# Block-sparse attention: a PSUM bank for each unit, three in turn, and the transposes moved behind the scores

### What does this kernel compute?

```python
q = (x @ Wq).reshape(b, s, H, DH).transpose(0, 2, 1, 3)   # k, v alike
kb, vb = k.reshape(b, H, nb, C, DH), v.reshape(b, H, nb, C, DH)
kc, vc = kb.mean(3), vb.mean(3)
sc = jnp.einsum('bhsd,bhnd->bhsn', q, kc) * scale
cmask = blk_end[None, :] <= t[:, None]
pc = msoftmax(sc, cmask[None, None])
oc = jnp.einsum('bhsn,bhnd->bhsd', pc, vc)                # compressed
sel_scores = jnp.where(not_own[None, None], pc, -1.0)
top_idx = jax.lax.top_k(sel_scores, NSEL - 1)[1]          # the best block
sk = jnp.take_along_axis(kb, idxf, axis=2)                # its keys, sv alike
...
o = g[..., 0:1] * oc + g[..., 1:2] * of + g[..., 2:3] * ow
```

### What does the change do?

The banks 0, 2 and 6 go round by unit: a unit keeps one bank for its scores, then its transposed differences, then its first hit. So the scores of unit k wait for the pick of unit k-3, and no longer for the differences of unit k-1. On PE the transposes of unit k-1 move from the end of the step to right behind the scores of unit k. On ACT the exponential and the hot key of unit k-1 move from the end of the step to ahead of the kept selection of unit k-3. The waits that guarded `ST` and `FI` go.

```diff
-        SC, FI, ST, PV = (st.bank[i] for i in (0, 2, 6, 7))
+        PV = st.bank[7]
+        UNIT_BANKS = [st.bank[i] for i in (0, 2, 6)]
...
+        def unit_bank(k):
+
+            return UNIT_BANKS[k % len(UNIT_BANKS)]
...
                     one, two, three = (behind(gi, k, lag) for lag in (1, 2, 3))
+                    if one:
+                        probabilities(*one)
+                        hot_keys(*one)
                     if three:
                         keep_selected(*three, 0)
...
                     if three:
                         keep_selected(*three, 1)
-                    if one:
-                        probabilities(*one)
-                        hot_keys(*one)
...
-                    if u0 + k:
-                        pe.wait_ge(m["below_ready"], u0 + k)
-                    ps = SC
+                    if u0 + k >= len(UNIT_BANKS):
+                        pe.wait_ge(m["pick_ready"], u0 + k - len(UNIT_BANKS) + 1)
+                    ps = unit_bank(k)
...
-                    if follows:
-                        pe.wait_ge(m["hot_ready"], u0 + k)
                     pe.wait_ge(m["below_ready"], u0 + k + 1)
...
                     pe.wait_ge(m["hot_ready"], u0 + k + 1)
-                    if follows:
-                        pe.wait_ge(m["pick_ready"], u0 + k)
...
                     if k < UNITS:
                         scores(gi, gi % GROUPS, k)
+                    if one:
+                        turn(*one)
                     if three:
                         gather(*three, 0)
                     if two:
                         compressed(*two)
-                        first_hit(*two, follows(two))
+                        first_hit(*two)
                     if three:
                         gather(*three, 1)
-                    if one:
-                        turn(*one, follows(one))
```

More of the change, by code:

```diff
@@ L945, in below_max @@
                         cols = slice(i * nk * P, (i + 1) * nk * P)
-                        last = nc.scalar.activation(below[k % 2][:, cols], SC[:, cols], ACT.Identity,
+                        last = nc.scalar.activation(below[k % 2][:, cols], unit_bank(k)[:, cols], ACT.Identity,
                                                     bias=c_sc[g][:, 0, j, head:head + 1], scale=-1.0)
@@ L953, in hot_keys @@
                         act.wait_ge(m["first_done"], gi * UNITS + k - 1)
-                    nc.scalar.activation(hot_t[k % 2][:], ST[:, :], ACT.Relu, bias=1.0, scale=-STEEP).then_inc(m["hot_ready"], 1)
+                    nc.scalar.activation(hot_t[k % 2][:], unit_bank(k)[:, :], ACT.Relu, bias=1.0, scale=-STEEP).then_inc(m["hot_ready"], 1)
                 def probabilities(gi, g, k):
@@ L960, in probabilities @@
                         act.wait_ge(m["cmp_done"], gi * UNITS + k - 1)
-                    nc.scalar.activation(prob_t[k % 2][:], ST[:, :], ACT.Exp, scale=-SCALE).then_inc(m["prob_ready"], 1)
+                    nc.scalar.activation(prob_t[k % 2][:], unit_bank(k)[:, :], ACT.Exp, scale=-SCALE).then_inc(m["prob_ready"], 1)
                 def pick_first(gi, g, k):
@@ L968, in pick_first @@
                         act.wait_ge(m["gathered"], gi * GATHERS + gathers(k - 2)[-1][0] + 1)
-                    nc.scalar.activation(pick[k % 2][:], FI[:, :], ACT.Relu).then_inc(m["pick_ready"], 1)
+                    nc.scalar.activation(pick[k % 2][:], unit_bank(k)[:, :], ACT.Relu).then_inc(m["pick_ready"], 1)
                 def keep_compressed(gi, g, k):
@@ L1130, in scores, with turn @@
                     last.then_inc(m["scored"], 1)
-                def turn(gi, g, k, follows):
+                def turn(gi, g, k):
                     u0 = gi * UNITS
                     head, tiles, nk = unit(k)
-                    w = len(tiles) * P
-                    if follows:
-                        pe.wait_ge(m["hot_ready"], u0 + k)
+                    w, ps = len(tiles) * P, unit_bank(k)
                     pe.wait_ge(m["below_ready"], u0 + k + 1)
@@ L1141, in turn, with first_hit @@
                         for i in range(len(tiles)):
-                            last = nc.tensor.transpose(ST[:, f * w + i * P:f * w + (i + 1) * P],
+                            last = nc.tensor.transpose(ps[:, f * w + i * P:f * w + (i + 1) * P],
                                                        below[k % 2][:, tile_cols(i * nk + f)], st.ident_f[:])
                     last.then_inc(m["turned"], 1)
-                def first_hit(gi, g, k, follows):
+                def first_hit(gi, g, k):
                     u0 = gi * UNITS
                     head, tiles, nk = unit(k)
-                    w = len(tiles) * P
+                    w, ps = len(tiles) * P, unit_bank(k)
                     pe.wait_ge(m["hot_ready"], u0 + k + 1)
-                    if follows:
-                        pe.wait_ge(m["pick_ready"], u0 + k)
                     src = hot_t[k % 2]
-                    last = mm(FI[:, 0:w * nk], st.first[:], src[:, 0:w * nk], start=True, stop=nk == 1)
+                    last = mm(ps[:, 0:w * nk], st.first[:], src[:, 0:w * nk], start=True, stop=nk == 1)
                     if nk == 2:
-                        last = mm(FI[:, w:2 * w], st.minus_ones[:], src[:, 0:w], start=False, stop=True)
+                        last = mm(ps[:, w:2 * w], st.minus_ones[:], src[:, 0:w], start=False, stop=True)
                     last.then_inc(m["first_done"], 1)
@@ L1198, in step @@
                     one, two, three = (behind(gi, k, lag) for lag in (1, 2, 3))
-                    follows = lambda u: gi > 0 or u[2] > 0
                     if k < UNITS:
                         scores(gi, gi % GROUPS, k)
+                    if one:
+                        turn(*one)
                     if three:
@@ L1347, in unit_max @@
                     dve.wait_ge(m["scored"], u0 + k + 1)
-                    sc = SC[:, :].rearrange("p (t n) -> p t n", t=T)
+                    sc = unit_bank(k)[:, :].rearrange("p (t n) -> p t n", t=T)
                     v.tensor_reduce(top, sc, X_AXIS, ALU.max).then_inc(m["max_ready"], 1)
```

### Where does the old version spend its time?

How to read it: one execution, slowest core, us unless ns; L and a number is a source line. 1 busy time by engine, 2 the same in 40 slices (tenths; PEclk the granted TensorE clock), 3 DMA queues, 4 the chain that set the end, 5 groups by cost and what they waited for, 6 DMA issues and landing times. The chain is left out here.

```text
span 1122.5 us, 20815 instructions; the slowest of 8 cores (1112.8 to 1122.5 us)
## 1 busy us (share of the span) xinstructions
PE 965.4 (86%) x6684; PEld 829.3 (74%) x6780; DVE 822.0 (73%) x1625; ACT 747.2 (67%) x2074; POOL 664.2 (59%) x811
## 2 busy tenths in 40 slices
PE   5479989989998989788987888899989888788698
PEld 4268878978887878778887778798878778744443
DVE  4455877787778778976787778777887788966544
ACT  3349686858685968567865877586859775643343
POOL 1242585958595858484866558685867686781000
PEclk9679897988798989889998999897989898988799
DMA  3034032203220422013300432042204220000000
GB/s 89 20 84 96 10 90 70 65 5 90 53 63 6 94 69 63 4 30 76 82 23 1 95 90 50 2 98 55 56 1 109 65 82 1 11 20 1 5 6 10
DMA packets 39482, 54.41 MB, mean 48 GB/s; under 512 B 11280, under 2 KB 29136, under 8 KB 39248
## 3 DMA queue, kind: packets, MB, share of 16 engines
q1 hardware_dynamic: 39216, 52.78, 20.2%
q10 hardware_dynamic: 160, 0.30, 0.1%
HBM read 5.85 MB, written 1.05 MB: 6 GB/s over the span
## 5 line engine op out<-in xcount | busy, mean ns | idle before, releaser
L1192 PE MATMUL bank<-kv_part,pick 128*128 128x256 f32 x1536 | 274.1, 318 | 5.6 <-DVE k_selected L1368 3.7
L1192 PEld LDWEIGHTS bank<-kv_part,pick 128*128 128x128 f32 x1536 | 223.2, 206 | 24.4 <-issue 8.7
L1171 PEld LDWEIGHTS bank<-v_block_mean,prob_t 128*128 128x128 f32 x1536 | 205.6, 207 | 0.0
L1171 PE MATMUL bank<-v_block_mean,prob_t 128*128 128x34 f32 x1536 | 205.5, 281 | 0.0
L946 ACT ACTIVATE below_max<-bank,c_scores 128x256 f32<-128x256 f32 x256 | 112.1, 511 | 111.2 <-DVE c_scores L1349 111.0
L443 POOL TENSOR_TENSOR v_prod<-v_sel,exps 128x512 f32<-128x512 f32 x128 | 134.5, 1051 | 52.5 <-DVE w_scores L1338 28.1
L1127 PE MATMUL bank<-k_stack,q_stack 128*128 128x128 f32 (+1 forms) x512 | 108.3, 318 | 65.0 <-ACT below_max L946 50.1
L870 ACT ACTIVATE v_sel<-bank 128x256 f32<-128x256 f32 x256 | 109.7, 429 | 79.9 <-PE bank L1192 77.7
L1349 DVE TENSOR_REDUCE c_scores<-bank 128x2 f32<-128x512 f32 (+1 forms) x192 | 131.8, 687 | 32.8 <-PE bank L1129 27.9
L1127 PEld LDWEIGHTS bank<-k_stack,q_stack 128*128 128x128 f32 x512 | 83.8, 210 | 97.4 <-issue 40.2
L804 POOL TENSOR_TENSOR v_prod<-tok_queries,tok_keys 128x256 f32<-128x256 f32 (+1 forms) x64 | 108.8, 1712 | 76.4 <-DVE exps L1408 65.6
(11 more groups left out here) (268 smaller groups left out, 1977.1 us busy)
## 6 DMA issues: line engine op xcount, KB each, us to landing
q_stack<-q_parts SPq DMA_DIRECT2D x256, 128.0 KB, 2.3
k_stack<-k_part SPq DMA_DIRECT2D x256, 32.0 KB, 1.9
prev_keys<-tok_keys SPq DMA_DIRECT2D x32, 63.5 KB
prev_values<-tok_values_gates SPq DMA_DIRECT2D x32, 63.5 KB
w_in<-attn_w SPq DMA_DIRECT2D x4, 396.0 KB, 3.4
q_parts<-moe_w SPq DMA_DIRECT2D x1, 1024.0 KB, 5.2
conv_w_raw<-conv_w SPq DMA_DIRECT2D x2, 288.0 KB, 5.1
tokens_dram<-tokens SPq DMA_DIRECT2D x2, 256.0 KB, 2.0
```

The lines of the kernel that those rows point to most:

```text
L1171: last = mm(PV[:, i * VW:(i + 1) * VW], prob_t[k % 2][:, tile_cols(f * len(tiles) + i)], vc[g][:, f, head, :], start=f == 0, stop=f == nk - 1)
L1192: last = mm(GA[n % 2][:, t * 2 * GD:(t + 1) * 2 * GD], pick[k % 2][:, tile_cols(f * len(tiles) + j - tiles[0])], cols, start=f == 0 and a ...
```

### What were the times without the change?

| what | value |
|---|---|
| median of 3 runs | 1120.78 us (1118.02 to 1126.32) |
| the profiled execution's own time | 1124.3 us |
| its span (slowest core; all cores) | 1122.5 us (1112.8 to 1122.5) |
| granted PE clock, mean of each core | 0.893 to 0.909 |
| busy PE, DVE, ACT, POOL | 965.4, 822.0, 747.2, 664.2 us |
| 200 to 400 us of the span: busy PE, DVE, ACT | 184.6, 158.1, 151.0 us |

### What was predicted before the run?

The prediction took PE as nearest to the limit in attention (busy 184.6 of 200 us). Longer waits of 38 us, less about 15 us given back, plus about 5 us, made 28 us more: 1149 us, range 1105 to 1185 us.

### Did it help?

Change in run time: +2.0%.

The kernel after took 1145.72 us (median of 4 runs, 1144.25 to 1149.28), against 1123.55 us for the kernel before (median of 4 runs, 1118.02 to 1127.63). The ratio is 1.0198, with a 95% interval of 1.0155 to 1.0241: it is slower. One execution of a later kernel (ACT's pick ahead of the differences, 1120.92 us) fell in a slower state of the chip, in which one die shows a lower granted clock, and it is left out of that kernel's time and ratio.

A forecast was written before the change was run, and what follows sets the result against it.

The forecast's parts named there:

- the new condition is met later than the old one: Scores on PE: ACT ends the pick 0.66 us after the differences, so the scores' new wait is met later.
- 57 waits grow by 0.66 us each, 38 us,: PE's waits ahead of the scores: each of the 57 grows by 0.66 us, 38 us in all.
- such steps: Steps which had little slack: estimated to add about 5 us.
- moving the exponential and the hot key gives back about 15 us: ACT's step: moving the exponential and hot key into idle time gives back about 15 us.
- the sum came to 28 us: Whole kernel: 38 us of longer waits, about 15 us given back and about 5 us added make 28 us more.
- the early transposes and exponential relieve nothing that PE waits for: PE: it waited only 0.8 us for a pick and had no listed wait for a hot key, so nothing is relieved.
- much of ACT's lateness is DVE's maximum: ACT: much of its lateness comes from DVE's maximum, 94.5 us in 58 waits, and the pick still stands behind it.
- The strongest way to the other side: ACT reaches the pick early, most of 48 us of waits go, about 1090 us; faster by over 1% had chance 0.22.

### Why was the prediction right in its direction and its time, and where a step missed?

**The main cause.** The three banks replace the wait of the scores for the differences of one unit ago by a wait for the pick of three units ago, and ACT makes that pick behind the differences, which wait for DVE's maximum. PE's wait ahead of the scores, from 100 to 900 us, rose from 47.9 us (57 waits) to 82.9 us (78 waits). With the banks changed alone, and every order as before, the kernel took 1144.59 us against 1125.08 us for the kernel before measured beside it (ratio 1.0179), as much as the whole change (1.0198). The table has PE's busy and idle time over the span, as the mean of the six cores with complete records in each trace.

| kernel | busy PE, us | idle PE, us | idle ahead of the scores, us |
|---|---|---|---|
| before | 965.5 | 148.4 | 64.1 |
| the banks alone | 964.2 | 175.8 | 89.2 |
| after | 960.8 | 178.5 | 103.7 |
| after, ACT's old order | 963.4 | 184.5 | 104.2 |
| the two moves, old banks | 936.5 | 168.5 | 86.1 |
| after, ACT's pick ahead of the differences | 940.2 | 162.2 | 42.1 |

With ACT's pick put ahead of the differences and the same banks the kernel took 1110.54 us (ratio 0.9870). PE's idle time ahead of the scores fell by 61.6 us there, but 33.1 us of idle time now stand ahead of the transposes, which wait for the later differences (2.8 us in the kernel after). All of PE's idle time fell by 16 us and its busy time by 21 us. So this run shows that the place of the pick makes the wait, and only a part of its gain is that wait.

**That the new condition is met later than the old one** was right. In a step of the kernel after, the differences end at 189.59 us and the pick at 190.19 us.

**That 57 waits grow by 0.66 us each, 38 us,** was right in kind and too large. The banks alone cost 19.5 us (1144.59 against 1125.08 us). Unit by unit over the whole span (192 units, the median over the complete cores, waits over 0.05 us), the scores of 83 units waited before. With the banks alone 66 of them still wait, 0.31 us longer on average, which makes 20.5 us. 17 no longer wait, which gives 7.2 us back. 23 others now wait, 13.0 us in all. The prediction put such steps at 5 us and none as gone. A condition that comes 0.6 us later eats the slack of steps that showed no wait, and those aren't in a list of waits.

**That moving the exponential and the hot key gives back about 15 us** is the step that failed. The prediction set nothing against it for the early transposes. With both moves on top of the banks the kernel took 1145.72 us, with neither 1144.59 us: together they gave nothing back. With the early transposes alone on top of the banks it took 1156.55 us, 12 us more, because ACT then stands 124.6 us for gathered values (73.4 us with the banks alone). Moving the exponential and the hot key wins that back (ratio 1.0198 against 1.0303, about 12 us) and no more.

**That the sum came to 28 us where 22 us were measured** is therefore in part luck. Its term for the banks was about twice what they cost (38 us against 19.5 us), and the 15 us taken off for the moves weren't there. The two errors lie opposite to each other.

**That the early transposes and exponential relieve nothing that PE waits for** was right for the waits and missed what else they do. With both moves and the old banks, the waits for the differences even grew, from 47.9 to 66.5 us, and the kernel was still faster: 1113.1 us against 1125.08 us, ratio 0.9894. PE was busy for 29 us less, at a granted clock of 0.92 against 0.90. No term of the sum stood for the clock. With the new banks this gain didn't show, as the clock stayed at 0.90. What links the order of the work to the clock is not shown.

**That much of ACT's lateness is DVE's maximum** was right. With the pick ahead of the differences it no longer waits for the maximum, and PE's waits for the pick fell from 82.9 to 28.9 us. The strongest way to the other side, about 1090 us because ACT reaches the pick early, was a sound mechanism for a kernel that was not built: ACT reaches the pick early only if the pick doesn't stand behind the maximum. Even the kernel with the pick ahead did not reach that time.

### What carries over to other kernels?

When a buffer is made to rotate, ask which instruction now frees it and where that instruction stands in its engine's order: a third bank gives no room to run ahead if its release is queued behind the very result that released the old one. Before such a change is given up, try the order on the releasing engine; here one exchange on ACT turned 1.0198 into 0.9870, of which less than half was idle time of PE and the rest its clock. When a release comes later, count the steps that had no wait so far too: with the banks alone they brought 13.0 us, beside 20.5 us of longer waits in steps that had one. And price together the moves that come together: on top of the banks the early transposes cost about 12 us, and the early exponential and hot key only won them back.

### What did the runs show of the hardware that was not expected?

The order of the work moves the granted clock of PE, and with it the time, at about the same work. Here are 100 to 900 us of core 1, whose matmul records are complete, in four kernels: before, after, the moves without the banks, and the pick ahead of the differences. Columns: stretch, us, busy PE, PEld, DVE, ACT and POOL with their counts, granted clock, DMA share, GB/s.

```profile
100.00:900.00 800.00, 724.38 (x5321) 652.33 (x5320) 628.85 (x1254) 591.64 (x1728) 552.24 (x658) 0.91 0.23 54
```

```profile
100.00:900.00 800.00, 697.69 (x5202) 629.83 (x5202) 618.45 (x1233) 585.19 (x1676) 536.68 (x639) 0.91 0.23 53
```

```profile
100.00:900.00 800.00, 706.21 (x5405) 639.12 (x5405) 637.56 (x1267) 602.70 (x1749) 564.64 (x670) 0.94 0.24 55
```

```profile
100.00:900.00 800.00, 711.55 (x5443) 633.01 (x5441) 643.73 (x1280) 622.00 (x1761) 568.02 (x673) 0.96 0.24 56
```

The two fast kernels did more matmuls in these 800 us (5405 and 5443 against 5321) in less busy PE time (706.21 and 711.55 against 724.38 us). The same difference stands in all runs: the median clock of the cores was 0.918 to 0.924 in the four runs of the moves without the banks, and 0.898 to 0.907 in the seven of before beside them.

Here the clock fell behind a wait. These are stretches of 2 us on core 2 of after, around the step shown above, same columns:

```profile
188.00:190.00 2.00, 0.00 (x0) 0.00 (x0) 1.97 (x5) 1.25 (x4) 2.00 (x2) 1.00 0.00 0
190.00:192.00 2.00, 1.76 (x11) 1.72 (x12) 1.45 (x7) 1.77 (x6) 0.75 (x2) 0.76 0.00 0
192.00:194.00 2.00, 2.00 (x12) 2.00 (x11) 1.82 (x4) 1.38 (x5) 0.00 (x0) 0.50 0.02 5
```

PE stood still for the 2.54 us of the wait. From about 191 us on the clock is at its lower level, 0.50 (1.2 of 2.4 GHz), and it stays there until about 204.7 us. The Trainium skill says on the page "TensorE: Matmul & The Clock Gate", section "HAM oscillation — how this bites in real kernels", that a wait between groups of matmuls can throw the engine back to half rate, so that the next group starts slow; the trace agrees, with 0.50 right behind the wait. The waits in the page's example are for a DMA and last about 3 to 5 us; here 2.54 us stood before the fall, and in the kernel before a wait of 1.60 us did (core 2, up to 289.76 us).

What differs between the kernels is how often the clock falls and how long it stays low. Counted from 100 to 900 us on each core, it fell 17 to 22 times before and stayed low for 7.6 us on average. With the moves on the old banks it fell as often, 16 to 20 times, but for 5.2 us. With the pick ahead it fell only 10 to 13 times, for 6.0 us. In the kernel after, the stretches were shorter than before too, 5.9 us, but there were more of them, 22 to 25, so its clock stayed where it was. That the kernel with the pick ahead falls less often goes with its short waits ahead of the scores, 0.9 us at most on core 2, against 2.1 us before, but no run shows that these are the cause. What ends the low stretches sooner in the kernel with the moves on the old banks, whose waits ahead of the scores are in total longer than before (66.5 against 47.9 us), stays open; no run here isolates it.
